# Earlier prologues at two stage borders, and late steps one expert later

## The diff under test

Late steps: the turn of the last group's feed-forward input moves from behind expert 2 of group 1 to behind expert 3, and all that follows it moves likewise; the wait for the attention output's reading (z_read) moves from ahead of the first product to ahead of expert 1's second product, and the banks used change. Attention 3's prologue: the norm of groups 0 and 1 and the turns, queries and keys of group 0 are issued between the experts of the last group of the last layer (first_steps), and the add of the last group to the stream moves into attention 3. The last stage's prologue: the norm of groups 0 and 1, and for group 0 the turn, the router, the exponential and the first three chunks of the up product are issued in the last group of attention 3 (last_steps), and in the last stage group 1's router and up product go ahead of the turn of group 0's gates. New tiles lie in memory that is no longer read (Y, w1_first); the rest of the diff only passes them around.

```diff
@@ -491,11 +505,12 @@
 
             if ph == 1:
                 pe.wait_ge(s.z_read, G0)
-            if cross:
+            if cross and not early:
                 transpose_ctx(0, 0)
-            transpose_x(0, 0)
-            project_q(0, 0)
-            project_k(0, 0, s.exp_done if U0 else s.xt_ready, U0 if U0 else 1, ST[:, 0, :])
+            if not early:
+                transpose_x(0, 0)
+                project_q(0, 0)
+                project_k(0, 0, s.exp_done if U0 else s.xt_ready, U0 if U0 else 1, ST[:, 0, :])
             project_v(0, 0, s.on_ready if S0 else s.xt_ready, S0 if S0 else 1, OB)
             begin_rounded(0, 0)
...
@@ -558,11 +573,25 @@
                             project_v(g + 1, 1 - par, s.z_read, G0 + g)
                     if u == 7 and feed:
                         ff_down(g - 2)
+                    if coming and last:
+                        if u == 5:
+                            pe.wait_ge(s.z_read, G0 + NG - 1)
+                            coming.turn(pe, MA)
+                        if u == 6:
+                            coming.route(pe, MA)
+                        if u == 7:
+                            coming.up(pe, 0)
 
             over_groups(pe, NG, body, LEAD)
             weigh(NG - 1, 1, UNITS - 1)
+            if coming:
+                coming.up(pe, 1)
             turn_output(NG - 1, GB - 1)
-            if not ff:
+            if coming:
+                coming.up(pe, 2)
+                transpose_out(NG - 1, 1, coming.s.ex_ready, 1)
+                project_out(NG - 1, False)
+            elif not ff:
                 transpose_out(NG - 1, 1, s.z_read, G0 + NG - 1)
...
+            if cross and not early:
                 ct_copy(0, 0)
-            xt_copy(0, 0)
-            q_bias(0, 0)
-            k_bias(0, 0, ST[:, 0, :])
+            if not early:
+                xt_copy(0, 0)
+                q_bias(0, 0)
+            k_bias(0, 0, MA if early else ST[:, 0, :])
             q_lows(0, 0, range(4))
 
...
@@ -670,6 +700,11 @@
                     if u in (5, 6) and feed:
                         relu(g - 2, u - 5)
                     exps(g, u)
+                    if coming and last:
+                        if u == 5:
+                            coming.copies(act, MA)
+                        if u == 6:
+                            coming.expo(act, MA)
                     if u == 0 and not last:
                         xt_copy(g + 1, 1 - par)
...
@@ -790,9 +825,12 @@
                     short_aggregate(dve, s.li, LI0 + g, tin)
                     apply_input(g, g)
 
-            begin(0)
-            begin(1)
+            if not early:
+                begin(0)
+                begin(1)
             first_heads()
+            if early:
+                dve.wait_ge(s.shifted, 2)
             if ph == 0:
                 dve.wait_ge(s.rest, 16 * 5)
...
@@ -840,6 +878,15 @@
                         values(g + 1, 1 - par)
                     if u == 7 and feed:
                         ff_read(g - 2)
+                    if coming and last:
+                        if u == 0:
+                            dve.wait_ge(s.z_added, 2)
+                        if u in (0, 4):
+                            coming.statistics(dve, u // 4)
+                        if u in (1, 5):
+                            coming.aggregate(dve, u // 4)
+                        if u in (3, 7):
+                            coming.apply(dve, u // 4)
                     if ff and last and u in (1, 4):
                         dve.wait_ge(s.f_added, u // 4 + 1)
                         ln_stats(dve, ff.first, input_source(u // 4), tfirst[u // 4])
...
                 for i in range(2):
                     at = HE * i + HD
                     pool.memset(VE[:, :, :, :].rearrange("p b (a i) c -> p (b a) i c", i=2)[:, :, i, at:at + 1], 1.0)
-            if norm_in:
+            if norm_in and not early:
                 short_root(pool, s.li, LI0, tin, K.eps, K.power)
                 short_root(pool, s.li, LI0 + 1, tin, K.eps, K.power)
-            q_difference(0)
+            if not early:
+                q_difference(0)
             k_difference(0, 0)
+            if early:
+                pool.tensor_tensor(group(X, NG - 1), group(X, NG - 1), group(Y, NG - 1), ALU.add).then_inc(s.shifted, 1)
             spread(0, 0, 0)
             if ph == 0:
...
@@ -977,6 +1029,11 @@
                     short_root(pool, ff.first, 1, tfirst[1], K.eps, K.power)
                 if not norm_out and not first:
                     output(g - 1, 1 - par)
+                if coming and last:
+                    pool.wait_ge(s.q_done, G0 + NG)
+                    coming.weights(pool)
+                    coming.root(pool, 1)
+                    coming.low(pool)
                 if ff and some(g - 2):
                     ff_output(g - 3)
...
+def first_steps(s, T, NG, X, CS, W, bq, K):
+
+    G0, C0, LI0 = 2 * NG, NG, NG
+    def turn_context(pe, bank):
+        pe.wait_ge(s.c_loaded[0], 8 * C0 + 16)
+        for b in range(GB):
+            ins = pe.transpose(bank[:, b * P:(b + 1) * P], CS[:, 0, b, :], K.ident)
+        ins.then_inc(s.c_transposed, 1)
+
+    def turn(pe, bank):
+    def queries(pe, bank):
+        pe.wait_ge(s.xt_ready, G0 + 1)
+        pe.matmul(bank, W[:, 0, :], T.XT[:, 0, :], start=True, stop=True).then_inc(s.q_done, 1)
+
+    def keys(pe, bank):
+        pe.wait_ge(s.xt_ready, G0 + 1)
+        pe.matmul(bank, W[:, 1, :], T.CT[:, 0, :], start=True, stop=True).then_inc(s.k_done, 1)
+
+    def bias(act, bank):
+        act.wait_ge(s.q_done, G0 + 1)
+        act.wait_ge(s.qd_ready, G0)
+        act.activation(T.qT, bank, ACT.Identity, bias=bq)
+        act.activation(T.qF, bank, ACT.Identity, bias=bq).then_inc(s.q_ready, 1)
+
+    def difference(pool):
+        pool.wait_ge(s.q_ready, G0 + 1)
+        pool.wait_ge(s.ql_ready, G0)
+        pool.tensor_tensor(T.qD, T.qT, T.qF.bitcast(F32), ALU.subtract).then_inc(s.qd_ready, 1)
+
+    return Names(T=T, s=s, LI0=LI0, statistics=statistics, apply=apply, turn_context=turn_context,
+                 copy_context=copy_context, turn=turn, copy=copy, queries=queries, keys=keys, bias=bias,
+                 difference=difference)
+
...
@@ -1238,7 +1355,7 @@
                 if isinstance(n, int) and n == 2:
                     pe.wait_ge(late.s.relu, 2 * NG - 2)
                 if isinstance(n, int) and n == 3:
-                    pe.wait_ge(late.s.relu, 2 * NG - 1)
+                    pe.wait_ge(late.s.yt_ready, NG)
                 if isinstance(n, int) and n == 4:
                     pe.wait_ge(late.s.f_read, NG)
                 for b in range(GB):
...
@@ -1283,6 +1400,8 @@
                     pe.wait_ge(s.fold_read, 2)
                 if some(k - 1):
                     pe.wait_ge(s.combined, k - 1)
+                if isinstance(k, int) and k == 1:
+                    pe.wait_ge(late.s.z_read, 2 * NG)
                 pe.wait_ge(s.gelu_done, FC * (k + 1))
                 for b in range(GB):
...
                     late.down(pe, NG - 2, TP)
-                if at == (1, 2):
+                if at == (1, 3):
                     pe.wait_ge(late.s.f_read, NG - 1)
                     late.turn(pe, NG - 1, TP)
-                if at == (1, 3):
-                    late.up(pe, NG - 1, 0, TP)
                 if at == (2, 1):
                     pe.wait_ge(s.xh_ready, 4)
+                    late.up(pe, NG - 1, 0, TP)
+                if at == (2, 2):
                     late.up(pe, NG - 1, 1, TP)
-                if at == (2, 2):
+                if at == (2, 3):
                     late.down(pe, NG - 1, TP)
 
-            late.turn_out(pe, HB[:, 0, :])
+            late.turn_out(pe, HB[:, 3, :])
             pe.matmul(TP[:, 0:NL * E].rearrange("p (l e) -> p l e", l=NL), K.ones, D.rw[:, :, 0:E],
                       start=True, stop=True)\
               .then_inc(s.fold_done, 1)
             fold(0)
-            late.project_out(pe, HB[:, 1, :])
+            late.project_out(pe, YB[:, 1, :])
             pe.wait_ge(s.fold_read, 1)
             transposes(0, 0, 0)
             turn_fold(0)
             router(0, 0, 0)
             turn_logits(0, 0)
-            pe.wait_ge(late.s.z_read, 2 * NG)
             up(0, 0, 0, 0)
 
             def body(l, g, par, last):
...
@@ -1361,6 +1479,15 @@
                     if e == 1 and nxt:
                         turn_logits(*nxt)
                     late_step(tail_at(l, g, e))
+                    if ending(l, g) and e == 0:
+                        pe.wait_ge(s.xh_ready, NL * NG)
+                        first.turn_context(pe, TP)
+                    if ending(l, g) and e == 1:
+                        first.turn(pe, TP)
+                    if ending(l, g) and e == 2:
+                        pe.wait_ge(s.r_read, NL * NG)
+                        first.queries(pe, RB)
+                        first.keys(pe, TP)
                     if e == E - 2 and next_prepared(l, g):
```

(181 more changed lines are left out.)

55 lines of the change are left out of this document (33 added, 22 removed).

## The program it belongs to

```python
def attend(q_in, kv_in, ...):                  # 16 heads of width 8
    scores = q @ k.T / sqrt(8)                 # causal in the first attention
    return softmax(scores) @ v

out1 = layernorm(attend(x, x) @ Wo1 + x)       # attention 1
out2 = layernorm(attend(out1, ctx) @ Wo2 + out1)   # attention 2
h    = layernorm(relu(out2 @ W_ff1) @ W_ff2 + out2)
x    = x + h
y    = layernorm(x)
for l in range(4):                             # experts: 4 layers of 4 experts, all computed
    comb = top2(softmax(y @ router[l]))
    y = sum_e comb[e] * (y + gelu(xhat @ w1[l, e]) @ w2[l, e])
x    = x + y
x    = x + attend(layernorm(x), ctx) @ Wo      # attention 3
z    = layernorm(x)                            # last stage: 8 small experts and a shared one
out  = x + sum_e gate[e] * (gelu(z @ W1[e]) @ W2[e]) + gelu(z @ Ws1) @ Ws2
```

## Where the time went without the edit

| | us |
|---|---|
| median of three executions | 1708.94 |
| the profiled execution, its time | 1706.99 |
| its span | 1705.2 |
| TensorE busy in it | 1600.6 |
| VectorE, ScalarE, GpSimd busy | 964.5, 900.1, 706.5 |
| mean granted TensorE clock, share of full speed | 0.959 |
| TensorE busy in 530 to 570 us, and granted clock | 28.05 of 40, 0.83 |
| TensorE busy in 1370 to 1390 us, and granted clock | 15.19 of 20, 0.69 |
| TensorE busy in 1580 to 1600 us, and granted clock | 13.64 of 20, 0.67 |
| longest waits of TensorE: for L1102, at the kernel's start, for last_XS | 11.9, 11.9, 7.6 |
| attention 3, later groups: turn of CS, turn of XS, queries, keys | 0.66, 0.63, 1.08, 1.02 |
| last stage, group 0: turn of last_XS, router | 1.11, 1.87 |
| one table load of ScalarE at the last stage's start | 1.28 |

### Profiler output for the unedited kernel

How to read it: one execution, slowest core, us unless ns; L and a number is a source line. 1 busy time by engine, 2 the same in 40 slices (tenths; PEclk the granted TensorE clock), 3 DMA queues, 4 the chain that set the end, 5 groups by cost and what they waited for, 6 DMA issues and landing times. The chain is left out here.

```text
span 1705.2 us, 41955 instructions
## 1 busy us (share of the span) xinstructions
PE 1600.6 (94%) x16138; PEld 1300.0 (76%) x16138; DVE 964.5 (57%) x3228; ACT 900.1 (53%) x1394; POOL 706.5 (41%) x878
## 2 busy tenths in 40 slices
PE   6999989999877999999999999999999979998798
PEld 4767756666566888889898898988989946665677
DVE  4666656666778566544445444454444266664764
ACT  3776747767433444444444444444444457775563
POOL 3344332445434363752446534465354333321321
PEclk8999979999978999999999999999999989999788
DMA  5000000000000000010000200000000000000000
GB/s 168 3 3 3 3 14 15 8 8 2 33 1 1 1 16 41 2 56 2 1 0 1 69 1 1 0 1 1 1 1 0 1 13 15 14 1 2 7 20 26
DMA packets 18571, 23.62 MB, mean 14 GB/s; under 512 B 1504, under 2 KB 15328, under 8 KB 17376
## 3 DMA queue, kind: packets, MB, share of 16 engines
q1 hardware_dynamic: 18400, 21.27, 3.8%
HBM read 19.17 MB, written 2.10 MB: 12 GB/s over the span
## 5 line engine op out<-in xcount | busy, mean ns | idle before, releaser
L1412 ACT ACTIVATE moe_HT<-ps,moe_B 128x512 f32<-128x512 f32 x512 | 341.5, 692 | 325.1 <-PE ps L1276 324.3
L1534 DVE SCALAR_TENSOR_TENSOR moe_ACC<-ps,moe_G,moe_ACC 128x128 f32<-128x128 f32 x384 | 108.0, 344 | 322.5 <-POOL moe_ACC L1647 210.8
L1289 PEld LDWEIGHTS ps<-moe_W,moe_HT 128*128 128x128 f32 x2048 | 238.7, 193 | 11.2 <-DVE moe_ACC L1534 4.9
L1289 PE MATMUL ps<-moe_W,moe_HT 128*128 128x128 f32 x2048 | 242.4, 277 | 3.7 <-DVE moe_ACC L1534 3.7
L1289 PEld LDWEIGHTS ps<-shared,moe_HT 128*128 128x128 f32 x2048 | 237.2, 192 | 6.6 <-issue 2.2
L1289 PE MATMUL ps<-shared,moe_HT 128*128 128x128 f32 x2048 | 240.3, 276 | 0.0
L1274 PE MATMUL ps<-moe_XH,moe_WH 128*128 128x512 f32 x512 | 215.8, 422 | 3.8 <-DVE shared L1052 3.8
L1637 POOL TENSOR_TENSOR moe_ACC<-Y,moe_SG 128x512 f32<-128x512 f32 x32 | 33.5, 1048 | 417.8 <-DVE moe_SG L1522 408.7
L1276 PE MATMUL ps<-moe_XL,moe_WH 128*128 128x512 f32 x512 | 202.2, 395 | 0.0
L1275 PE MATMUL ps<-moe_XH,moe_WL 128*128 128x512 f32 x512 | 201.7, 394 | 0.0
L723 DVE TENSOR_REDUCE negm_a<-ps 128x8 bf16<-128x1024 f32 x128 | 156.3, 1221 | 57.2 <-PE ps L386 53.4
(11 more groups left out here) (295 smaller groups left out, 3163.4 us busy)
## 6 DMA issues: line engine op xcount, KB each, us to landing
CS<-ctx_d SPq DMA_DIRECT2D x16, 256.0 KB, 2.9
shared<-mw_d SPq DMA_DIRECT2D x4, 1024.0 KB, 5.9
w_first<-mw_d SPq DMA_DIRECT2D x2, 1024.0 KB, 5.4
moe_W<-mw_d SPq DMA_DIRECT2D x2, 1024.0 KB, 6.0
out_d<-last_O SPq DMA_DIRECT2D x8, 256.0 KB, 2.3
rows<-rows_d SPq DMA_DIRECT2D x1, 896.0 KB, 4.5
const<-const_d SPq DMA_DIRECT2D x1, 670.0 KB, 4.0
X<-x_d SPq DMA_DIRECT2D x2, 256.0 KB, 3.6
```

The costliest lines, as they stand in the source:

```text
L1289: ins = pe.matmul(YB[:, e % 2, b * P:(b + 1) * P], HT[:, e % 2, c, b * P:(b + 1) * P], W2[l % 2][:, e, c, :], start=c == 0, stop=c == FC - 1)
L1412: act.activation(HT[:, e % 2, c, :], HB[:, c, :], ACT.Gelu, bias=B1[:, j:j + 1])\
L1534: ins = dve.scalar_tensor_tensor(out=seq(Y, g, b) if e == E - 1 else ACC[:, par, b:b + 1, :], in0=YB[:, e % 2, b * P:(b + 1) * P].unsqueez ...
```

## Measured

New time over old: 0.989, so faster.

The changed kernel takes 1688.12 us (median of four executions, 1687.67 to 1689.05), the kernel before 1707.45 us (1705.38 to 1710.42): a ratio of 0.989, 95% interval 0.9874 to 0.9905. The profiled execution took 1688.06 us.

What follows compares the result with a forecast made beforehand. The prediction took TensorE to bound the kernel, idle at three places and then running at a lower granted clock. Savings of 6.4 + 7 + 7 = 20.4 us gave 1688.5 us, between 1679 and 1698 us.

Steps and rivals of the forecast that it cites:

- Late steps: At the late turn among the experts, one more down product ahead fills 6.4 us of TensorE's 11.95 us wait for VectorE.
- the wait for the attention output's reading (z_read): At the first product: taking this wait off should give nothing, since VectorE's chain to the next group's norm ends no earlier.
- Experts to attention 3: From VectorE's last combine to the first scores: about 10.4 us go, moved work costs about 3.4 us, net 7 us.
- Attention 3 to the last stage: At the last stage's start: 4.5 us and group 1's 5 us up product gained, 2.5 us cost in attention 3; net 7.
- The way it could have ended slower: VectorE's six norm steps and 5.9 us of moved TensorE work on the path, later waits returning: about 1719 us; slower 0.02.

## Review

### Why the prediction was right in the sum, and where its terms were not

The change gains because TensorE, busy 94% of the time, stood idle at three places for work that could have been issued earlier, and it is now issued there. Measured from the experts' first turn to the end of the span, where all eight traces can be compared, the changed kernel takes 1224.8 us and the kernel before 1242.2 us: 17.4 us. With the late steps alone put back it takes 4.0 us more, with attention 3's prologue alone put back 7.1 us, with the last stage's prologue alone put back 6.2 us; the three add up to 17.3 us. That accounts for the effect to within about half a microsecond, and the prologue of attention 3 is the largest part.

- The forecast was 1688.5 us and the measured median 1688.12. That it came within 0.4 us is luck: the three forecast terms sum to 20.4 us, the three measured ones to 17.3 us. Two things outside the reasoning made up for the difference of 3.1 us. The forecast was taken from the earlier median of 1708.94 us, while the kernel before came out at 1707.45 us in the comparison. And of the 19.3 us between the two medians about 2 us lie outside what the change touches: in the first pair of traces the changed kernel reached the experts 1.97 us earlier, in a second pair 2.73 us later, though the stages up to there are the same in both.
- **Late steps, forecast 6.4 us, measured 4.0 us: the step that was mis-sized.** The forecast was that one expert's work, 6.4 us, put ahead of the turn, fills that much of TensorE's wait there. That mechanism was right: the wait falls from 11.95 to 5.64 us, and by group 5 the kernel is 7.0 us ahead. But the same part moved the root of the last late norm (the step on GpSimd that turns a variance into the norm's factor) behind the gating of group 4, some 10 us of GpSimd's work. VectorE then waits 10.9 us for it, its combines in group 4 come late, and TensorE's wait there grows from 3.06 to 4.76 us, followed by products at half the clock (granted clock 0.50 from 644.15 to 648 us): 3.55 us come back. With that root alone moved ahead of the gating, the wait is 3.06 us again and the time from the experts' first turn to the end 3.4 us shorter. So with the root in its old place the late steps are worth 7.4 us (1228.82 us with them put back, 1221.45 with the root early), of which about 0.5 us belong to the one execution that was traced with them put back. The forecast priced what the new order takes off TensorE's list and did not read the other engines' lists in their new order.
- The forecast that taking the wait for the attention output's reading (z_read) off the first product gives nothing was right: TensorE starts the first product without the 3.76 us wait, and then waits 8.24 us instead of 5.47 for VectorE's norm of group 1; the stretch takes 30.52 us against 30.55.
- **Experts to attention 3, forecast 7 us net, measured 7.1 us.** The forecast was that with norm, turn and projection done early only the passage between the blocks and the heads stay. The gap from VectorE's last combine to the first scores falls from 15.92 to 5.91 us (forecast 10.4 us less, measured 10.0). The moved turns, queries and keys cost 2.6 us in the experts' last group, not 3.4: a row's duration includes its overlap with the next, so the summed durations were more than the moved products added. Attention 3 behind it takes 195.55 us, and 195.10 with this prologue alone put back: 0.45 us that the sum did not have, and whose cause stays open. The errors nearly cancel.
- **Attention 3 to the last stage, forecast 7 us net, measured 6.2 us.** The forecast had three parts: ScalarE's table loads, gelus and copies pace the start of the last stage, near 12 us instead of 16.2 up to the turn of the gates, so 4.5 us go; group 1's up product, 5 us, is done in that wait; the moved work costs 2.5 us in attention 3. ScalarE paces the start as forecast, if by little: TensorE's turn of the gates ends at 1577.19 us and their copy starts behind the last gelu at 1577.51. The turn begins 11.4 us behind the stage's start (16.2 before), the spread behind the copies 13.4 us (19.0 before), and the passage from the last projection to the spread is 5.7 us shorter. But group 1's up product brought only about 1 us: with it out of the way VectorE sets the next distance, which falls from 14.86 to 13.86 us. VectorE's weighting and norm come first, the gates of group 1 (6.2 us) behind them, and TensorE waits for norm and gates. The work that was put into attention 3 cost 0.2 us there and not 2.5: with the last stage's prologue alone put back, that stage took 195.33 us instead of 195.55. The work fills waits that TensorE had at that stage's end (1.11 and 0.51 us in the kernel before, one of 0.36 us left of them), and the last projection behind it takes 1.16 us at a granted clock of 1.00, where it took 2.07 us at 0.50 before. Three errors that partly cancel left the term nearly right.
- The way it could have ended slower, VectorE's norm steps and TensorE's moved products all on the path, did not come about: in the experts' last group VectorE still waits 1.1 to 4.6 us for TensorE ahead of each combine, and attention 3 as a whole, with six norm steps of the last stage in it, grew by 0.9 us (194.66 to 195.55).

The Trainium skill's page "ScalarE: Activation LUTs", section "What ACT_TABLE_LOAD costs", puts a switch to another set at about 1.28 us for the load and 1.38 us for a drain. The trace agrees with the load (1.28 us) and shows no drain: a gelu ends at 1570.92, the load starts at 1570.94, and the exponential starts at 1572.23, right where the load ends at 1572.22. With the page's drain at each of the three loads the last stage's chain would have been some 4 us longer than it was, an estimate from that section's figure.

### What to carry to other kernels

When a step is moved later on one engine's list, go through every other engine's list for what is moved along with it: an instruction of 1 us put behind 10 us of unrelated work on GpSimd took back half of what the move had won on TensorE. A prologue that is issued in the last group of the stage ahead was worth, here, the gap it removed less the spacing, not the durations, of the products that it added; the helping engines had waits to take their part of it in. At the end of a stage where TensorE was waiting, added work cost almost nothing (0.2 us). Where executions scatter by more than the effect, compare the stretch behind the last unchanged instruction in the traces: it repeats to 0.14 and 0.76 us here, while whole executions of one kernel differ by up to 6.6 us.

### What the runs showed of the hardware

- The unchanged stages take a different time in each execution: the experts' first turn starts between 461.45 and 467.75 us in eight traces. The granted clock shows part of it: 0.91 in the stretch from 20 to 60 us in the changed kernel's first trace and 0.83 in the first trace of the kernel before; 0.79 between 220 and 260 us in both, and 0.70 there in the three traces that reach the turn last. It does not show all of it: the changed kernel's second trace has 0.91 and 0.79 as its first has, and reaches the turn 2.7 us later. What sets the clock there stays open.
- After an idle time of 5.64 us as after one of 11.95 us, TensorE came back at half its clock, 1.2 instead of 2.4 GHz (granted clock 0.50; products of 0.63 us, then 0.40). In all eight traces this lasts 3.9 to 4.2 us behind the turn, whether the wait was 5.6 or 11.9 us: halving the wait removed the wait's own length and next to nothing of the slow stretch behind it.
- The four operations that apply the late norm on VectorE took 3.68 us with the root moved ahead, while GpSimd was gating, and 1.12 us in the changed kernel, where GpSimd was waiting for them. GpSimd's operations beside them took 1.12, 1.27 and 1.05 us, against 1.05, 1.27 and 1.05 for the same ones in the changed kernel. The Trainium skill's page "Trainium Architecture — The Big Picture", section "What this means for kernel authors", calls the port that VectorE and GpSimd share an exclusive lock; these two rows agree with that, VectorE having stood behind GpSimd. Not every operation of VectorE is held up: the four of the combine just ahead (618.52) ran beside GpSimd's first product (618.68) in 1.12 us, their usual time.
